# The sums of h's tiles from GpSimd to VectorE, the stores to ScalarE, the bias through an identity matmul

## The edit

The three sums of a pair (`combos`) move from GpSimd's list to VectorE's, at the head of the next iteration, and the last pair's behind the loop. VectorE's layernorm step stands ahead of the accumulator additions, the row maximum of the softmax comes one iteration earlier, and ScalarE's `rstd` right behind its `square`. In the last stage the stores go to ScalarE's list, the bias of the tiles that take it on TensorE comes from an identity times the full bias tile where it was a row of ones times a bias row, tile 30 is now one of these, and `final(0)` stands behind all of M's units.

```diff
--- before.py
+++ after.py
@@ -250,7 +250,6 @@
         CB = XNF[:, 0:2048].bitcast(F32)
         FT = RT[:, 0:1024]
         T1 = RT[:, 1024:1280]
-        CROW = SCB[0:1, :]
 
         HBANK = (PS[4], PS[7])
         ACC = {1: PS[0][:, 0:256], 2: PS[0][:, 256:512], 5: PS[1][:, 0:256], 3: PS[2][:, 0:256], 4: PS[2][:, 256:512],
@@ -398,7 +397,7 @@
 
         def by_pe(t):
 
-            return t % 3 == 1
+            return t % 3 == 1 or t >= NT - 2
 
         def sums(k):
             return sum(1 for i in range(k + 1) if not by_pe(i // 2))
@@ -561,22 +560,6 @@
                     po.wait_ge(sem["hb"], HBN[key] + 1)
                 po.dma_start(piece(s, i), src[i + (8 if s >= 2 else 0)]).then_inc(sem[f"pc{i % 4 if s == 0 else i % 7}"], 16)
 
-            def combos(n):
-
-                if n >= 4:
-                    po.wait_ge(*named(y_done(n - 4)))
-                po.wait_ge(sem["sq"], n + 1)
-                h, g = hr(n), gr(n)
-                h4 = h.rearrange("p (k t) -> p k t", k=4)
-                po.tensor_tensor(g[:, 128:384], h[:, 0:256], h[:, 256:512], ALU.add).then_inc(sem["cmb"], 1)
-                po.tensor_tensor(g[:, 0:128], h[:, 0:128], h[:, 384:512], ALU.add).then_inc(sem["cmb"], 1)
-                po.tensor_tensor(g[:, 384:640].rearrange("p (k t) -> p k t", k=2), h4[:, 1:3, :], h4[:, 0:4:3, :],
-                                 ALU.subtract).then_inc(sem["cmb"], 1)
-
-            def out_store(t):
-                po.wait_ge(sem["fadd"], t + 1)
-                po.dma_start(out_d[t * 128:(t + 1) * 128, :], final_x(t)).then_inc(sem[f"so{t % NXF}"], 16)
-
             for i in range(32):
                 po.wait_ge(sem[f"w{i % 8}"], 16 * (i // 8 + 1))
                 po.tensor_copy(fc_dst(i), STG1[i % 8]).then_inc(sem["wcast"], 1)
@@ -592,7 +575,6 @@
                 po.wait_ge(sem["wcast"], DST_FREE[k])
                 po.tensor_copy(pr_dst(16 + k), STG2[i]).then_inc(sem["wcast"], 1)
             for n in range(NP):
-                combos(n)
                 if 1 <= n < 5:
                     load_piece(WqkT_d, 0, n - 1)
                 if n in (6, 7):
@@ -610,10 +592,6 @@
                     fc = n - LAST - 3
                     po.wait_ge(sem["hb"], h_read(LAST + (1 if fc < 4 else 3)))
                     po.dma_start(wqt(fc), WqkT_d[fc]).then_inc(sem["lwq"], 16)
-            for t in range(NT - 1):
-                out_store(t)
-            for i in range(NXF):
-                po.wait_ge(sem[f"so{i}"], 16 * (1 if i == NXF - 1 else 2))
 
         def pe_prog(pe):
             def transposes(m, cp):
@@ -921,7 +899,7 @@
                     pe.wait_ge(sem[f"lx{m % NXN}"], 16 * (m // NXN + 1))
                 xn = final_xn(t // 2)
                 if by_pe(t):
-                    pe.matmul(FB[k % 4][:], ONES[0:1, :], CROW[:, nh * 512:(nh + 1) * 512], start=True, stop=False)
+                    pe.matmul(FB[k % 4][:], I128[:], SCB[:, nh * 512:(nh + 1) * 512], start=True, stop=False)
                 for c in range(CH):
                     ins = pe.matmul(FB[k % 4][:], xn[:, c * 256 + (t % 2) * 128:c * 256 + (t % 2) * 128 + 128],
                                     mmat(c)[:, nh * 512:(nh + 1) * 512],
@@ -979,9 +957,7 @@
                 if u == 8:
                     bias_row()
                 m_unit(u)
-                if u == 12:
-                    final(0)
-            for k in range(1, 2 * NT):
+            for k in range(2 * NT):
                 final(k)
 
         def act_prog(ac):
@@ -1087,7 +1063,11 @@
                 for nh in range(2):
                     ac.copy(CB[:, nh * 512:(nh + 1) * 512], PS[2 + nh][:]).then_inc(sem["cbev"], 1)
                 ac.wait_ge(sem["cbev"], 2)
-                ac.copy(CROW, CB[0:1, :]).then_inc(sem["crow"], 1)
+                ac.copy(SCB, CB).then_inc(sem["crow"], 1)
+
+            def out_store(t):
+                ac.wait_ge(sem["fadd"], t + 1)
+                ac.dma_start(out_d[t * 128:(t + 1) * 128, :], final_x(t)).then_inc(sem[f"so{t % NXF}"], 16)
 
             def silu(t):
                 ac.wait_ge(sem[f"xf{t % NXF}"], 32 * (t // NXF + 1))
@@ -1139,6 +1119,8 @@
                 b, p = 2 + n // 16, n % 16
                 relu(n)
                 square(n)
+                if n - 1 in STATS_AT:
+                    rstd(STATS_AT[n - 1])
                 for kind, m, cp in sides(n):
                     if kind == "tr":
                         tr_out(m, cp)
@@ -1148,8 +1130,6 @@
                             xn_store(m)
                 if p == 0 and n > 0:
                     acc_copy(b - 1)
-                if n - 1 in STATS_AT:
-                    rstd(STATS_AT[n - 1])
                 if n in CNT1_AT:
                     k = CNT1_AT[n]
                     cnt_store(FIRST_ORDER[k], 5 * (k + 1))
@@ -1174,7 +1154,12 @@
                 if u >= 12:
                     silu(u - 12)
             for t in range(4, NT):
+                out_store(t - 4)
                 silu(t)
+            for t in range(NT - 4, NT - 1):
+                out_store(t)
+            for i in range(NXF):
+                ac.wait_ge(sem[f"so{i}"], 16 * (1 if i == NXF - 1 else 2))
 
         def dve_prog(ve):
             def ln_stats(gt):
@@ -1223,6 +1208,18 @@
                 ve.wait_ge(sem["fold"], 4 * p + 1)
                 ve.tensor_tensor(wblk(p, 1), wblk(p, 1), wblk(p, 3), ALU.subtract).then_inc(sem["fold"], 1)
                 ve.tensor_tensor(wblk(p, 2), wblk(p, 2), wblk(p, 0), ALU.subtract).then_inc(sem["fold"], 1)
+
+            def combos(n):
+
+                if n >= 4:
+                    ve.wait_ge(*named(y_done(n - 4)))
+                ve.wait_ge(sem["sq"], n + 1)
+                h, g = hr(n), gr(n)
+                h4 = h.rearrange("p (k t) -> p k t", k=4)
+                ve.tensor_tensor(g[:, 128:384], h[:, 0:256], h[:, 256:512], ALU.add).then_inc(sem["cmb"], 1)
+                ve.tensor_tensor(g[:, 0:128], h[:, 0:128], h[:, 384:512], ALU.add).then_inc(sem["cmb"], 1)
+                ve.tensor_tensor(g[:, 384:640].rearrange("p (k t) -> p k t", k=2), h4[:, 1:3, :], h4[:, 0:4:3, :],
+                                 ALU.subtract).then_inc(sem["cmb"], 1)
 
             def acc_add(b, i):
                 y11, y12, y21, y22 = (YS[:, o:o + 256] for o in (0, 256, 1024, 1280))
@@ -1453,8 +1450,12 @@
             first_y_evac()
             for n in range(NP):
                 b, p = 2 + n // 16, n % 16
+                if n > 0:
+                    combos(n - 1)
                 for key in sides(n):
                     side_out(key)
+                if n in NORM_AT:
+                    ln_norm(NORM_AT[n])
                 if b > 2 and p == 0:
                     for i in range(7):
                         acc_add(b - 1, i)
@@ -1464,16 +1465,15 @@
                     spike(b - 1, p - 3)
                 if n in STATS_AT:
                     ln_stats(STATS_AT[n])
-                if n in NORM_AT:
-                    ln_norm(NORM_AT[n])
                 for k in SCALE_AT.get(n, ()):
                     scale_wt(*k)
                 if n < 3:
                     fold(13 + n)
-                if n == SQ:
+                if n == SQ - 1:
                     soft_rowmax("q")
-                if n == SK:
+                if n == SK - 1:
                     soft_rowmax("k")
+            combos(NP - 1)
             for i in range(7):
                 acc_add(NB - 1, i)
             bias_diag()
```

## The computation

```python
def ffn(x, W_fc, W_proj):
    h = jnp.square(jax.nn.relu(jnp.einsum('bsd,fd->bsf', x, W_fc)))     # 1024 -> 4096
    y = jnp.einsum('bsf,df->bsd', h, W_proj)                            # 4096 -> 1024
    def step(mem, _):
        reset = spike_fn(mem - 1.0)
        mem = 0.9 * mem + y - reset
        return mem, spike_fn(mem - 1.0)
    _, spks = jax.lax.scan(step, jnp.zeros_like(y), None, length=5)
    return jnp.sum(spks, axis=0) / 5

def attn(xn, ...):                       # additive attention: pooled q and k per head
    mixed_q = xn @ Wq + bq
    mixed_k = xn @ Wk + bk
    ...                                  # softmax over the sequence, pooled_q, pooled_k
    return (pooled_k * mixed_q) @ Wt + bt + mixed_q

xn = layernorm(x)
out = x + attn(xn) * silu(ffn(xn))
```

## The kernel as it stood

| | before |
|---|---|
| time, median of 3 runs | 1122.55 us (1122.06 to 1123.26) |
| the profiled execution's own time | 1122.5 us |
| span of the profile, slowest core | 1120.9 us (cores 1113.6 to 1120.9) |
| granted TensorE clock, mean of a core | 0.988 to 0.995 |
| TensorE busy | 1084.1 us (97%) |
| VectorE busy | 517.2 us (46%) |
| ScalarE busy | 419.4 us (37%) |
| GpSimd busy | 605.2 us (54%) |
| chain that ended last | TensorE 81%, VectorE 8%, issue 5% |
| L926, products of the last stage | 512 matmuls, 115.7 us |
| L571, L572, L573, the sums on GpSimd | 978, 578, 755 ns each, 224 of each |

### One profiled run, no edit

One profiled execution on the slowest core, in us unless ns is written; L12 is line 12 of the kernel. 1 busy time (PEld: TensorE's weight loads), 2 busy tenths in 40 slices (PEclk: granted clock), 3 DMA queues, 4 the chain that ended last, 5 costly groups with the idle time before them and its releaser, 6 DMA issues.

```text
span 1120.9 us, 25361 instructions; the slowest of 8 cores (1113.6 to 1120.9 us)
## 1 busy us (share of the span) xinstructions
PE 1084.1 (97%) x8998; PEld 761.3 (68%) x8998; DVE 517.2 (46%) x787; ACT 419.4 (37%) x748; POOL 605.2 (54%) x811
## 2 busy tenths in 40 slices
PE   5999999999999999999999999999999999999996
PEld 4444477787877777777877788788777777544442
DVE  4355366545436452423232323332255144558986
ACT  2340043545454545443333334333434343442220
POOL 3555378565657464756576755656676667001110
PEclk8999999999999999999999999999999999999998
DMA  9999834232333232322544544335522039839982
GB/s 285 325 334 291 274 45 89 77 121 97 118 119 118 84 116 100 100 63 70 169 87 63 106 142 134 104 99 171 92 79 73 6 96 253 277 125 302 322 300 116
DMA packets 59742, 166.46 MB, mean 148 GB/s; under 512 B 6882, under 2 KB 15202, under 8 KB 59106
## 3 DMA queue, kind: packets, MB, share of 16 engines
q1 hardware_dynamic: 39744, 116.93, 33.8%
q0 software_dynamic: 10224, 26.74, 10.2%
q10 hardware_dynamic: 9650, 21.15, 5.1%
HBM read 137.54 MB, written 37.75 MB: 156 GB/s over the span
## 4 chain that ended last, share of the span: by engine, by line
PE 81%; DVE 8%; issue 5%; DMA 2%; POOL 1%; ACT 1%; DVEq 0%; SPq 0%; ACTq 0%; POOLq 0%
PE PS L700 32%; PE PS L725 16%; PE PS L714 15%; PE PS L672 5%; PE PS L659 4%; PE PS L926 3%; PE PS L894 2%; DVE RT L1397 2%; PE PS L819 1%; PE PS L810 1%; DVE SMF L1186 1%; PE PS L758 1%; DMA XTP<-WqkT 1%; DVE AB L1405 1%; DVE X L1400 1%
## 5 line engine op out<-in xcount | busy, mean ns | idle before, releaser
L700 PE MATMUL PS<-XNF,AB 128*128 128x256 bf16 x3584 | 429.1, 273 | 0.1
L700 PEld LDWEIGHTS PS<-XNF,AB 128*128 128x128 bf16 x3584 | 351.2, 98 | 89.2 <-issue 1.2
L571 POOL TENSOR_TENSOR RS<-RS 128x256 bf16<-128x256 bf16 x224 | 219.0, 978 | 299.9 <-ACT RS L1045 299.1
L1037 ACT ACTIVATE RT<-PS 128x512 f32<-128x512 f32 x224 | 134.0, 598 | 408.5 <-PE PS L700 403.3
L725 PE MATMUL PS<-AB,RS 128*128 128x512 bf16 x896 | 266.5, 379 | 0.0
L714 PE MATMUL PS<-AB,RS 128*128 128x256 bf16 x1568 | 244.8, 272 | 3.3 <-POOL RS L573 2.2
L714 PEld LDWEIGHTS PS<-AB,RS 128*128 128x128 bf16 x1568 | 143.9, 97 | 39.8 <-issue 5.5
L573 POOL TENSOR_TENSOR RS<-RS 128x256 bf16<-128x256 bf16 x224 | 169.0, 755 | 0.0
L1275 DVE SCALAR_TENSOR_TENSOR CNT<-YS,CNT 128x1024 bf16<-128x1024 f32 x120 | 160.3, 1336 | 5.2
L1045 ACT ACTIVATE RS<-RT 128x512 bf16<-128x512 f32 x224 | 141.2, 630 | 20.7
L572 POOL TENSOR_TENSOR RS<-RS 128x128 bf16<-128x128 bf16 x224 | 129.4, 578 | 0.0
(11 more groups left out here) (151 smaller groups left out, 831.1 us busy)
## 6 DMA issues: line engine op xcount, KB each, us to landing
AB<-Wfc SPq DMA_DIRECT2D x32, 512.0 KB, 11.3
AB<-x SPq DMA_DIRECT2D x32, 512.0 KB, 12.8
out<-AB POOLq DMA_DIRECT2D x31, 512.0 KB, 8.1
X<-x SPq DMA_DIRECT2D x28, 512.0 KB, 4.0
AB<-Wproj SPq DMA_DIRECT2D x26, 512.0 KB, 11.5
XTP<-xtm_scratch SPq DMA_DIRECT2D x44, 256.0 KB, 3.1
XTP<-xn_scratch SPq DMA_DIRECT2D x18, 512.0 KB, 3.6
AB<-xn_scratch SPq DMA_DIRECT2D x16, 512.0 KB, 15.9
```

The costliest lines, as they stand in the source:

```text
L571: po.tensor_tensor(g[:, 128:384], h[:, 0:256], h[:, 256:512], ALU.add).then_inc(sem["cmb"], 1)
L700: ins = pe.matmul(hbk(("h", n))[:, half * 256:(half + 1) * 256], fc_cols(2 * (n % 16) + half, c), xnf(b)[:, c * 256:(c + 1) * 256], start= ...
L1037: ac.activation(RB, hbk(("h", n)), AF.Relu).then_inc(sem["ha"], 1)
```

## On the chip

Change in run time: +0.96%.

| | before | after |
|---|---|---|
| time, median | 1122.48 us (4 runs, 1122.06 to 1123.26) | 1133.29 us (4 runs, 1132.52 to 1134.37) |
| ratio to before | | 1.0096, 95% interval 1.0079 to 1.0114 |
| span of the profile, slowest core | 1120.9 us | 1132.8 us |
| start of M's units (end of the main loop), median of the 8 cores | 960.1 us | 981.5 us |
| from there to the end of the span, median of the 8 cores | 159.2 us | 149.3 us |

The change makes the kernel 10.8 us slower: the main loop takes 21.5 us longer, and what follows it 9.9 us less. Both halves have to be explained.

A forecast was written before the change was run, and what follows sets the result against it. TensorE, busy for 97% of the span, was taken to bound the kernel where the change acts; 25 + 3 - 2.2 - 0.8 + 0.4 gave about +25 us, so 1148 us, between 1137 and 1156.

The forecast's parts named there:

- The wait at the boundaries: Main loop: TensorE waits for the sums of p=0 behind seven additions, 1.9 us at each of 13 boundaries, 25 us.
- statistics: At two of the boundaries two bn_stats (0.68 us each) and their aggregate (0.21) stand between on VectorE: 3 us more.
- The three sums: On VectorE at a block boundary: estimated at 0.7 to 1.1 us from additions of 0.42 and 0.69 us.
- this way out: Sums of p=0 get through ahead of the additions: stalls vanish, gains of 2.2 and 0.4 us leave 1120 us; faster 0.06.
- What goes from the loop: Main loop: taking the sums off GpSimd gives back TensorE's waits for them, 2.2 us from 230 us on.
- the loop's forecast: Main loop's terms: 25 us at boundaries plus 3 for statistics, less 2.2 of waits for GpSimd's sums; 25.8 us slower.
- The last stage: After the loop: 0.8 us of waiting goes, two more bias matmuls add about 0.4; a gain of 0.4 us.
- a wait of 0.8 us less: Last stage: TensorE's wait of 0.8 us for ScalarE goes, as final(0) now covers it.
- 0.4 us of matmuls more: Last stage: two more bias matmuls on TensorE add about 0.4 us.
- The stores: Last stage: the stores moved to ScalarE find it idle most of the time; no time was put on them.

## Looking back

### Why the prediction had the direction right and the size wrong

The kernel became 10.8 us slower (1122.5 to 1133.3 us); 25 were forecast, with 1137 as the lower bound. The main cause of the measured slowdown is the one that was forecast: on VectorE the sums of the first pair of a block stand behind seven additions that wait for TensorE, and TensorE then waits for the sums, 26.0 us in all. What was missed is that the rest of the change, in the last stage, is a gain of 10 us.

- **The wait at the boundaries: right.** The prediction put 1.9 us at each of 13 boundaries and 3 us for statistics at two of them, 28 in all. The trace after has 13 waits of TensorE for VectorE's sums, 26.0 us: eight of 1.65 us, two of 1.87 and 2.00, two of 3.20 with the statistics, and one of 2.57, where the softmax's row maximum, which the change moves one iteration up, stands in the way too; that one had no term. The three sums, estimated at 0.7 to 1.1 us, take 0.79 by their mean durations, and 0.61 from the first start to the last end in the last block, as they overlap. With the additions put behind those sums and nothing else altered the kernel took 1097.4 us instead of 1133.3, and no wait was left on the slowest core. The prediction named this way out and priced it at 1120 us, 22 us too high: the last stage's gain was not in it, nor were the other waits that go and the falls of the clock.
- **What a wait does to the clock: not in the sum.** Several of the waits, of 1.65 to 3.2 us, were followed by products at a granted clock of 0.50, that is 1.2 GHz. Over the loop the falls took some 8.5 us (median of the cores) against 2.6 before, so another 6 us on the slow side. The Trainium skill, page TensorE: Matmul & The Clock Gate, Part 1, names 1.2 and 2.4 GHz as the clock's idle and busy states; the stretches at 0.50 and 1.00 agree.
- **What goes from the loop: too small.** The prediction took 2.2 us, TensorE's waits for GpSimd's sums. But the change also moves the layernorm step ahead of other work and the row maximum one iteration up, and TensorE's waits for these (4.1 and 1.2 us) and two short ones (1.1) vanished too: 8.6 us in all. With the sums on VectorE and these moves, and the last stage left as it was, the kernel took 1141 us, 19.5 more than before. That the loop's forecast, 25.8 us, came near the 21.5 measured is partly luck: the clock left out (5.9) and the waits left out (6.4) nearly cancel.
- **The last stage: the step that failed.** The prediction counted a wait of 0.8 us less and 0.4 us of matmuls more, a gain of 0.4 us. With the last stage's changes alone (stores on ScalarE, bias through the identity, tile 30's bias on TensorE, the first half tile behind all of M's units) the kernel took 1111.5 us, 10.4 less. Three things were overlooked:
  - *The end of the program.* The stores were judged by ScalarE's idle time alone. But with stores on GpSimd the program's end waits for GpSimd's drain, 5.85 us that start only when its last store is done; SyncE, finished at 1116.0, stood until 1120.9. Moving the stores to ScalarE and nothing else took 5.3 us off.
  - *The bias matmul with one row.* The change of its form had no term. In the trace before, the matmul behind it and the bias matmul itself each start 0.1 us late, 0.42 us in a tile of two halves, and TensorE's stretch became 4.5 us shorter with the identity in its place. Only 2.5 us of it reached the time alone, as VectorE, busy for 104.4 of 119 us of the stage before, then ended later behind TensorE.
  - *VectorE at the last tiles.* Tile 30 was priced by its two matmuls on TensorE, and not by the additions that VectorE is spared. The 2.6 us of the gain that the stores and the identity leave belong to tile 30 and the first half tile together; how they divide is open.

Put together from the runs: 26.0 of waits and 5.9 of clock lost, 8.6 of other waits and 9.9 behind the loop gained; that makes +13.4 against +10.8 measured. Of the 2.6 us between them 0.9 lie ahead of the loop, which begins at 139.9 us after and 140.8 before (medians of the cores), where the change does nothing. The other 1.7 stay open; the clock's term is an estimate, and the waits are those of one core.

The end of the trace before would have shown half of the missing 10 us: the last addition ends at 1113.0 us and the span at 1120.9. A change that touches who issues the last stores has to be priced by those 8 us as well; 5.3 of them went.

### What to carry to other kernels

When work moves to another engine, price its place in that engine's order, not its duration: here 0.79 us of sums behind a blocked queue cost 2 us of TensorE per block, and putting the seven additions behind the sums turned a loss of 10.8 us into a gain of 24 (1097.4 us). Cost each hunk of a mixed change in the stretch where it acts, down to the last semaphore; the loop's part here was +19.5 us and the last stage's -10.4. A gain of one engine in a balanced stage counts only as far as the next engine can follow: 4.5 us of TensorE's time alone gave 2.5.

### What the runs showed of the hardware that was not expected

- GpSimd's drain at the end of the program took 5.85 us behind its last store; in kernels without those stores it took 5.0 to 18.1 us but began at 901.6 to 956.5 us, where it cost nothing.
- The clock of TensorE fell to half behind waits as short as 1.65 us, though not behind each of them: two cores with the same waits lost some 6.8 and 12.0 us. With the additions behind the sums, and so without the waits, it did not fall once in the loop on any core.
- VectorE's spike comparisons took 1336 ns with GpSimd forming sums and 1218 ns with GpSimd idle, as means of all 120. In the kernel before, 107 of them lie mostly beside GpSimd's work and took 1346 ns, the 11 that do not touch it 1221. The Trainium skill, GPSIMD Engine Reference, section Key points, says that GpSimd shares its SBUF interfaces with VectorE; the trace agrees, by 10%.
